# The folding rounds of the small attention's weights, placed between the steps of the state-space layer's end

## The chip, the cores and the metric

The kernel runs as one program on one core of a Trainium2 chip. The metric is the device time of one execution in microseconds (us), as the median of several runs; lower is better. One execution was also recorded by the hardware profiler, which gives every instruction its start, its length and what it waited for.

## The reference, cut to what matters

The reference is a small language model tower: token embedding, a large attention, a mixture-of-experts layer, a state-space layer, and a last block with a small attention (8 heads) and a routed mixture of experts. Each layer is added to the activations `h` (64 x 128 tokens of 128 values). The change concerns the seam between the state-space layer and the last block:

```python
# state-space layer: per path, an exponential decay over time is convolved with the projected input,
# read out again and projected back
h = h + qhd_forward(layernorm(h), input_proj, output_proj, a_log, b_proj, c_proj, ...)
# last block, first half
n = layernorm(x) * ln1_g + ln1_b
q, k, v = n @ wq + bq, n @ wk + bk, n @ wv + bv
x = x + softmax(q k^T / sqrt(dk)) v @ wo + bo
# last block, second half: h2 goes to the router and to the experts
h2 = layernorm(x) * ln2_g + ln2_b
probs = softmax(h2 @ router_w + router_b)
```

The kernel doesn't multiply activations by the gains `ln1_g` and `ln2_g` or add `ln1_b` and `ln2_b` to them. It folds them into the weights once: `wq`, `wk`, `wv` and `router_w` are scaled row by row, and what the biases contribute becomes new bias vectors (`qkv_b`, `router_b`, `ctx_bias`, `router_sum`, `router_ctx`, and eight further columns beside `wo`, `ao_router`). These results depend on weights alone, not on the activations.

## The kernel before

The program is written by hand, one instruction stream for each engine (`sp`, `pool`, `dve`, `act`, `pe`), with explicit semaphores. Each engine executes its own stream in order. There are six phases, 0 to 5. `finish(eng, phase)` drains an engine and counts on `phase_done[phase]`; `enter(eng, phase)` waits until four engines have counted on the phase ahead, so a phase starts only when all four are through with the one before. `pe.wait_ge(sem, n)` holds an engine's stream until a semaphore has reached n.

Eight PSUM banks are used: `A[0..1]`, `B[0..1]`, `C[0..1]`, `D` and `E`. `arena` is one large SBUF tile that every phase cuts up anew.

**Phase 2** is the state-space layer. After its weights are made (which uses banks D and E) and the activations have gone through `run_groups(..., states, ...)` on all engines, a tail of four steps follows, each on data that the step before made:

- step 1: `pe` multiplies `mixer` with `zs` into `A[0]` and `A[1]` (L1693, two matmuls of 512 columns), `dve` copies both to `zm` (L1225);
- step 2: `pe` does 16 matmuls with `decays` into `B[0]` and `B[1]` (L1697), `dve` copies both to `hb` (L1229);
- step 3: `pe` transposes eight blocks of `hb` into bank C (L1702), `act` copies them to `hT` (L1449);
- step 4: for q in 0 to 7 and h in 0 and 1, `pe` does one matmul of 512 columns into `A[h]` or `B[h]` by turns (L1709), and `dve` adds each to the activations `H` (L1235). From q = 2 on the matmul waits for the addition made two values of q earlier.

A matmul of float32 data is two instructions (passes) in the trace; a transpose is one.

**Phase 3** is the small attention. On `dve` and `pe` it begins with the four folding rounds. A round is: `pe` waits on `d_prep_dve`, does one to four small matmuls or transposes into D or E, and counts on `d_prep_pe`; `dve` waits for that, evacuates the banks, scales weights, drains and counts on `d_prep_dve`, which releases the next round. `dve` does two copies first (L1240, L1241). The matmuls are L1718 to L1719, L1721 to L1723, L1725 to L1726 and L1728. `pool` waits for `d_prep_dve` to reach 3 (L641) before it zeroes the tile `vals` (L642), and `act` waits for that and loads the table of the exponential. The six weight tiles that the rounds read were fetched by `sp` at the end of phase 1 (`dw_in`).

Then comes `attend`, a software pipeline over the 64 rows: the first steps on `dve` are the statistics of rows (L1062, L1064), which `pool` turns into factors (L648 to L693); `dve` normalizes a row with them (L1292), and `pe` transposes it (L1742), after which the projections, scores and exponentials follow.

Phases 4 and 5 are the routing and the experts; each waits for the one before.

Of the kernel before, what the change touches and what calls it, by code (L numbers as in the profile page):

```python
# [9 lines left out]
I32 = mybir.dt.int32  # L10
# [5 lines left out]
P = 128  # L16
# [98 lines left out]
def build(nc, io, out, nb, where):  # L115
# [7 lines left out]
    with ExitStack() as ctx:  # L123
# [12 lines left out]
        def const(name, rows=P):  # L136
            a, w = where[name]
            return con[0:rows, a:a + w]
# [176 lines left out]
        def finish(eng, phase):  # L315

            eng.drain().then_inc(phase_done[phase], 1)
# [57 lines left out]
        scaled, bv_all, be2_all = room(2, P), room(P), room(P)  # L375
# [621 lines left out]
        def _(dve):  # L997
# [222 lines left out]
            run_groups(dve, states, groups + 1, peeled=4)  # L1220

# [4 lines left out]
            dve.drain().then_inc(c_dve, 1)  # L1226
            for h in range(2):
                dve.wait_ge(c_pe, 7 + h)
                dve.tensor_copy(hb[:, :, 8 * h:8 * h + 8].rearrange("p b n -> p n b"), B[h][:, 0:nh].rearrange("p (n b) -> p n b", b=nb))  # L1229
            dve.drain().then_inc(c_dve, 1)  # L1230
            for q in range(nb // 8):
                for h in range(2):
                    dve.wait_ge(c_pe, 10 + 2 * q + h)
                    rows = H[:, 8 * q + 4 * h:8 * q + 4 * h + 4, :]
                    dve.tensor_tensor(rows, rows, (A, B)[q % 2][h][:].rearrange("p (b d) -> p b d", b=4), ALU.add).then_inc(c_added, 1)  # L1235
            finish(dve, 2)
# [3 lines left out]
            dve.tensor_copy(named[:, :, P].bitcast(I32), const("token_number"))  # L1240
            dve.tensor_copy(be2_all, be2_col.broadcast_to([P, P]))  # L1241
            dve.drain().then_inc(d_prep_dve, 1)

            dve.wait_ge(d_prep_pe, 1)
            dve.tensor_tensor(qkv_b, qkv_b, D[:, 0:3], ALU.add)
            dve.tensor_tensor(router_b, router_b, D[:, 8:16], ALU.add)
            for w, scale in ((aq, g1_col), (ak, g1_col), (av, g1_col), (router_w, g2_col)):
                dve.tensor_scalar(w, w, scale, None, ALU.mult)
            dve.drain()
            dve.tensor_copy(bv_all, bv_col.broadcast_to([P, P]))  # L1250
            dve.tensor_scalar(bq_neg, bq_col, -DK ** -0.5, None, ALU.mult)
            dve.drain().then_inc(d_prep_dve, 1)
            dve.wait_ge(d_prep_pe, 2)
            dve.tensor_tensor(ctx_bias, D[:, 64:64 + P], bo, ALU.add)
            dve.tensor_copy(aoT, D[:, 192:192 + P])
            dve.tensor_copy(router_sum, D[:, 16:16 + MOE_E])
            dve.drain().then_inc(d_prep_dve, 1)
            dve.wait_ge(d_prep_pe, 3)
            dve.tensor_copy(ctx_biasT, E[:, 0:P])
            dve.tensor_copy(ao_router[:, P:P + MOE_E], D[:, 24:24 + MOE_E])  # L1260
            dve.drain().then_inc(d_prep_dve, 1)
            dve.wait_ge(d_prep_pe, 4)
            dve.tensor_copy(router_ctx, D[:, 32:32 + MOE_E])
            dve.drain().then_inc(d_prep_dve, 1)

# [258 lines left out]
        def _(pe):  # L1524
# [163 lines left out]

            run_groups(pe, states, groups + 1, peeled=4)
            nh = 8 * nb  # L1690
            pe.wait_ge(cz_evac, groups)
            for h in range(2):
                pe.matmul(A[h][:, 0:nh], mixer, zs.rearrange("p n b -> p (n b)")[:, nh * h:nh * h + nh], start=True,  # L1693
                          stop=True).then_inc(c_pe, 1)
            pe.wait_ge(c_dve, 5)
            for n in range(STATES):
                last = pe.matmul(B[n // 8][:, (n % 8) * nb:(n % 8) * nb + nb], decays[:, n, :], zm[:, n, :], start=True, stop=True)  # L1697
                if n % 8 == 7:
                    last.then_inc(c_pe, 1)
            pe.wait_ge(c_dve, 6)  # L1700
# [4 lines left out]
            for q in range(nb // 8):  # L1705
                for h in range(2):
                    if q >= 2:
                        pe.wait_ge(c_added, groups + 2 * (q - 2) + h + 1)
                    pe.matmul((A, B)[q % 2][h][:], hT[:, q, :], back8.rearrange("p b d -> p (b d)")[:, 512 * h:512 * h + 512],  # L1709
                              start=True, stop=True).then_inc(c_pe, 1)  # L1710
            finish(pe, 2)
# [3 lines left out]
            pe.wait_ge(dw_in, 6 * 16)  # L1715
            pe.wait_ge(d_prep_dve, 1)
            for k, w in enumerate((aq, ak, av)):
                pe.matmul(D[:, k:k + 1], w, be1_col, start=True, stop=True)  # L1718
            pe.matmul(D[:, 8:8 + MOE_E], be2_all, router_w, start=True, stop=True).then_inc(d_prep_pe, 1)  # L1719
            pe.wait_ge(d_prep_dve, 2)  # L1720
            pe.matmul(D[:, 64:64 + P], bv_all, ao, start=True, stop=True)  # L1721
            pe.matmul(D[:, 16:16 + MOE_E], const("ones"), router_w, start=True, stop=True)
            pe.transpose(D[:, 192:192 + P], ao, ident).then_inc(d_prep_pe, 1)  # L1723
            pe.wait_ge(d_prep_dve, 3)
            pe.matmul(D[:, 24:24 + MOE_E], aoT, router_w, start=True, stop=True)  # L1725
            pe.transpose(E[:, 0:P], ctx_bias, ident).then_inc(d_prep_pe, 1)  # L1726
            pe.wait_ge(d_prep_dve, 4)
            pe.matmul(D[:, 32:32 + MOE_E], ctx_biasT, router_w, start=True, stop=True).then_inc(d_prep_pe, 1)  # L1728
            pe.wait_ge(d_prep_dve, 5)

# [122 lines left out]
```

## Time and profile before

| | before |
|---|---|
| median of 3 runs | 1872.39 us (1871.69 to 1874.8) |
| the profiled execution's own time | 1870.92 us |
| its span, first to last instruction | 1869.1 us |
| mean granted TensorE clock | 0.928 |
| busy: TensorE, VectorE, ScalarE, GpSimd | 86%, 69%, 62%, 50% of the span |

In the trace PE is TensorE's matmuls, PEld its weight loads, DVE is VectorE, ACT ScalarE, POOL GpSimd; a name with q (DVEq) is the engine's sequencer, where drains and waits stand. "Idle before" is how long an engine stood before an instruction, and the name behind the arrow is what released it. The granted clock is a share of full speed: 1.00 is 2.4 GHz, 0.50 is 1.2 GHz. The profiled execution took 1.8 us more than its span; this part lies outside the first and the last instruction.

### The profile page before, as it was taken

The numbers are of one execution on the slowest core, as the hardware profiler recorded it, in microseconds if no ns is written. First come the engines' busy times: TensorE is split into PE (matmuls) and PEld (weight loads), VectorE is DVE, ScalarE is ACT, GpSimd is POOL, SyncE is SP. The second block draws the span as 40 slices with busy tenths as digits, with TensorE's granted clock in tenths as the row PEclk, the third lists the DMA queues.
The fourth block names the chain that finished last, engine by engine and source line by source line (L and its number), as shares of the span: only waits on it lengthen the run. The fifth ranks groups of instructions, "written<-read, shape, count | busy, mean of one in ns | idle before, by whom it ended". The sixth has DMA issues, their size and how long they took to land.

```text
span 1869.1 us, 43025 instructions
## 1 busy us (share of the span) xinstructions
PE 1602.6 (86%) x10623; PEld 1336.8 (72%) x10624; DVE 1289.2 (69%) x3678; ACT 1151.5 (62%) x3810; POOL 943.0 (50%) x1725
## 2 busy tenths in 40 slices
PE   4999999999999849999999986699999984018887
PEld 2999999999999737767777756477777763017776
DVE  6888888888888686776777766478888856004443
ACT  1666666666666526777777763089999970105554
POOL 2455555555555324444444441147777760755555
PEclk8999999999999959999999998889999995559999
DMA  7800000000000020000000000000000002113330
GB/s 221 88 0 0 0 0 0 0 0 0 0 0 0 2 70 1 1 0 0 0 0 0 0 7 0 0 8 12 17 11 14 15 18 90 48 29 48 49 45 17
DMA packets 53840, 37.90 MB, mean 20 GB/s; under 512 B 10496, under 2 KB 49564, under 8 KB 53556
## 3 DMA queue, kind: packets, MB, share of 16 engines
q1 hardware_dynamic: 41508, 30.99, 7.4%
q0 software_dynamic: 12272, 6.22, 2.5%
q8 instruction: 24, 0.39, 0.1%
q14 instruction: 36, 0.29, 0.1%
HBM read 22.00 MB, written 17.86 MB: 21 GB/s over the span
## 4 chain that ended last, share of the span: by engine, by line
PE 64%; DVE 10%; issue 8%; DVEq 6%; ACT 4%; POOL 3%; POOLq 2%; DMA 1%; SPq 1%; ACTq 0%
PE bank L287 20%; PE bank L1753 6%; PE bank L1558 6%; PE bank L1582 6%; PE bank L1550 6%; PE bank L1773 3%; PE bank L1590 3%; ACT bank L1404 3%; DVE parts L1160 3%; POOL sorted_x L703 2%; PE bank L1765 2%; DVEq L1327 2%; PE bank L1759 1%; DVEq L1332 1%; DVE arena L1144 1%
## 5 line engine op out<-in xcount | busy, mean ns | idle before, releaser
L287 PE MATMUL bank<-parts 128*128 128x512 f32 x2304 | 597.0, 404 | 15.6 <-DVE parts L1160 3.9
L287 PEld LDWEIGHTS bank<-parts 128*128 128x128 f32 x2304 | 415.8, 189 | 141.9 <-DVE parts L1160 60.9
L621 POOL TENSOR_TENSOR parts<-arena,parts 128x512 fp32r<-128x512 f32 x128 | 164.9, 1289 | 223.4 <-ACT parts L1397 223.4
L1404 ACT ACTIVATE bank<-bank,vecT 128x512 f32<-128x512 f32 x256 | 169.5, 662 | 108.9 <-PE bank L287 106.6
L1365 ACT ACTIVATE arena<-bank,small 128x128 f32<-128x128 f32 x512 | 180.3, 378 | 81.1 <-DVE small L1079 81.1
L1464 ACT ACTIVATE arena<-bank,small 128x128 f32<-128x128 f32 x512 | 180.0, 386 | 1.3 <-DVE small L1271 1.3
L715 POOL DMA_INDIRECT out<-arena x71 | 110.2, 1552 | 84.4 <-DVE arena L1343 80.5
L1171 DVE TENSOR_TENSOR bank<-bank,arena 128x512 f32<-128x512 f32 x128 | 89.3, 697 | 83.5 <-ACT bank L1404 83.5
L1372 ACT ACTIVATE arena<-bank 128x512 f32<-128x512 f32 x128 | 76.5, 598 | 111.6 <-PE bank L287 106.7
L1517 ACT ACTIVATE arena<-bank,arena 128x128 f32<-128x128 f32 x284 | 81.2, 369 | 86.1 <-PE bank L1810 86.1
L1753 PE MATMUL bank<-arena 64*128 64x256 f32 x512 | 130.0, 407 | 1.2 <-ACT arena L1464 1.0
L1582 PEld LDWEIGHTS bank<-arena 128*128 128x128 f32 x1024 | 124.1, 191 | 4.9
L1558 PE MATMUL bank<-arena 128*128 128x128 f32 x1024 | 124.9, 275 | 0.9 <-ACT arena L1358 0.9
L1550 PE MATMUL bank<-arena 128*128 128x128 f32 x1024 | 124.8, 275 | 0.0
L1582 PE MATMUL bank<-arena 128*128 128x128 f32 x1024 | 124.5, 275 | 0.0
L1558 PEld LDWEIGHTS bank<-arena 128*128 128x128 f32 x1024 | 119.5, 192 | 1.1 <-issue 1.1
L1550 PEld LDWEIGHTS bank<-arena 128*128 128x128 f32 x1024 | 119.4, 192 | 0.0
L1464 ACT ACTIVATION_READ_ACCUMULATOR arena<-bank,small 128x1 f32 x512 | 116.3, 227 | 0.0
L1365 ACT ACTIVATION_READ_ACCUMULATOR arena<-bank,small 128x1 f32 x512 | 110.9, 217 | 0.0
L1171 DVE TENSOR_TENSOR arena<-bank,arena 128x512 f32<-128x512 f32 x128 | 88.5, 692 | 30.2 <-ACT bank L1404 13.2
L1076 DVE TENSOR_REDUCE small<-bank 128x4 f32<-128x512 f32 x128 | 88.5, 691 | 30.3 <-PE bank L1550 30.3
L1753 PEld LDWEIGHTS bank<-arena 64*128 64x128 f32 x512 | 85.1, 188 | 30.9 <-issue 11.6
(370 smaller groups left out, 3573.5 us busy)
## 6 DMA issues: line engine op xcount, KB each, us to landing
sorted_x<-empty SPq DMA_DIRECT2D x1, 4579.5 KB, 53.2
arena<-sorted_x SPq DMA_DIRECT2D x71, 64.5 KB, 1.8
out<-big SPq DMA_DIRECT2D x16, 256.0 KB, 2.3
wide<-ids_rows SPq DMA_DIRECT2D x3, 896.0 KB, 11.3
big<-in_L_ffn_w SPq DMA_DIRECT2D x1, 2048.0 KB, 9.6
con<-in_constants SPq DMA_DIRECT2D x1, 1681.5 KB, 7.1
out<-arena POOLq DMA_INDIRECT x71
sorted_x<-wide,arena POOLq DMA_INDIRECT x64, 2.3
```

The costliest lines, as they stand in the source:

```text
L287: last = eng.matmul(dst, lhs[a], rhs[b], start=start and k == 0, stop=stop and k == 2)
L621: pool.tensor_tensor(hid_lo[:, c % 4], hid[:, (c // 2) % 2], hid_hi[:, c % 4].bitcast(F32), ALU.subtract).then_inc(lo_even, 1)
L715: pool.indirect_dma_start(out.rearrange("b t d -> (b t) d"), bass.IndirectOffsetOnAxis(ap=tile_token[:, n:n + 1], axis=0), tile_y[:, n, :] ...
L1076: dve.tensor_reduce(mx[:, m], heads4(C[h]), X, ALU.max)
L1171: dve.tensor_tensor(dst.rearrange("p (b d) -> p b d", b=4), ring[c % 4][:].rearrange("p (b d) -> p b d", b=4), w4[:, c, at(4 * g, 4)].unsq ...
L1365: last = act.activation(prob[:, c, :], C[h][:, k * P:k * P + P], ACT.Exp, bias=negm[:, c:c + 1], scale=SCALE, accum_out=rsum[:, c:c + 1])
L1404: act.activation(ring[c % 4][:], ring[c % 4][:], ACT.Gelu, bias=fb1[:, c:c + 1]).then_inc(gelu_done, 1)
L1464: last = act.activation(prob2[:, par % 2, c, :], C[h][:, k * P:k * P + P], ACT.Exp, bias=negm[:, c:c + 1], scale=-1.0, accum_out=rsum2[:, ...
L1550: last = pe.matmul(C[h][:, k * P:k * P + P], wq[:, c, :], gws[:, c, :], start=True, stop=True)
L1558: last = pe.matmul(E[:, 0:P], pts[:, c, :], us[:, (par + 1) % 2, c, :], start=c == 0, stop=c == HEADS - 1)
L1582: last = pe.matmul(A[h][:, k * P:k * P + P], wv[:, c, :], xws[:, c, :], start=True, stop=True)
L1753: last = pe.matmul(C[h][:, 256 * k:256 * k + 256], qT[m, par % 2], km[m, par % 2, 2 * k:2 * k + 2, :].rearrange("p h k -> p (h k)"), start ...
```

## The change

The four rounds leave the start of phase 3 and stand in the tail of phase 2 on both engines. The two first copies of `dve` and their drain follow `run_groups`. Round 1 (`fold_norms`) stands between steps 1 and 2, round 2 (`fold_bias`) between steps 2 and 3, round 3 (`fold_router`) inside step 4 after q = 2 on `pe` and after q = 3 on `dve`, round 4 (`fold_context`) inside step 4 after q = 5 on `pe` and after q = 6 on `dve`. The instructions in each round are the same as before, and so are their banks, D and E. The last wait of `pe` (`d_prep_dve` at 5) is gone; the streams of `pool`, `act` and `sp` aren't edited. The tiles `bv_all` and `be2_all`, which `aoT` and `ctx_biasT` share, lie at new places of `arena` (columns 10640 and 10768), where nothing of phase 2's tail lies; before they lay where phase 2 keeps data of its own.

```diff
-        scaled, bv_all, be2_all = room(2, P), room(P), room(P)
+        scaled = room(2, P)
+        bv_all, be2_all = arena[:, 10640:10640 + P], arena[:, 10768:10768 + P]
 (dve, after run_groups of phase 2)
+            dve.tensor_copy(named[:, :, P].bitcast(I32), const("token_number"))
+            dve.tensor_copy(be2_all, be2_col.broadcast_to([P, P]))
+            dve.drain().then_inc(d_prep_dve, 1)
+            def fold_norms():
+                dve.wait_ge(d_prep_pe, 1)
+                dve.tensor_tensor(qkv_b, qkv_b, D[:, 0:3], ALU.add)
+                dve.tensor_tensor(router_b, router_b, D[:, 8:16], ALU.add)
+                for w, scale in ((aq, g1_col), (ak, g1_col), (av, g1_col), (router_w, g2_col)):
+                    dve.tensor_scalar(w, w, scale, None, ALU.mult)
+                dve.drain()
+                dve.tensor_copy(bv_all, bv_col.broadcast_to([P, P]))
+                dve.tensor_scalar(bq_neg, bq_col, -DK ** -0.5, None, ALU.mult)
+                dve.drain().then_inc(d_prep_dve, 1)
+            def fold_bias():        # waits for d_prep_pe 2: ctx_bias, aoT, router_sum out of D
...
+            def fold_router():      # waits for d_prep_pe 3: ctx_biasT out of E, ao_router out of D
...
+            def fold_context():     # waits for d_prep_pe 4: router_ctx out of D
...
                 dve.tensor_copy(zm...)
             dve.drain().then_inc(c_dve, 1)
+            fold_norms()
...
             dve.drain().then_inc(c_dve, 1)
+            fold_bias()
             for q in range(nb // 8):
...
+                if q == 3:
+                    fold_router()
+                if q == 6:
+                    fold_context()
             finish(dve, 2)
 (pe)
+            def fold_norms():
+                pe.wait_ge(dw_in, 6 * 16)
+                pe.wait_ge(d_prep_dve, 1)
+                for k, w in enumerate((aq, ak, av)):
+                    pe.matmul(D[:, k:k + 1], w, be1_col, start=True, stop=True)
+                pe.matmul(D[:, 8:8 + MOE_E], be2_all, router_w, start=True, stop=True).then_inc(d_prep_pe, 1)
+            def fold_bias():
+                pe.wait_ge(d_prep_dve, 2)
+                pe.matmul(D[:, 64:64 + P], bv_all, ao, start=True, stop=True)
+                pe.matmul(D[:, 16:16 + MOE_E], const("ones"), router_w, start=True, stop=True)
+                pe.transpose(D[:, 192:192 + P], ao, ident).then_inc(d_prep_pe, 1)
+            def fold_router():
+                pe.wait_ge(d_prep_dve, 3)
+                pe.matmul(D[:, 24:24 + MOE_E], aoT, router_w, start=True, stop=True)
+                pe.transpose(E[:, 0:P], ctx_bias, ident).then_inc(d_prep_pe, 1)
+            def fold_context():
+                pe.wait_ge(d_prep_dve, 4)
+                pe.matmul(D[:, 32:32 + MOE_E], ctx_biasT, router_w, start=True, stop=True).then_inc(d_prep_pe, 1)
             for h in range(2):
                 pe.matmul(A[h][:, 0:nh], mixer, zs...)
+            fold_norms()
             pe.wait_ge(c_dve, 5)
...
+            fold_bias()
             pe.wait_ge(c_dve, 6)
...
                     pe.matmul((A, B)[q % 2][h][:], hT[:, q, :], back8...)
+                if q == 2:
+                    fold_router()
+                if q == 5:
+                    fold_context()
             finish(pe, 2)
             enter(pe, 3)
-            (the same four rounds in a row)
-            pe.wait_ge(d_prep_dve, 5)
```

## Rows read from the trace of the kernel before

**Rows 1.** The page: its first line, and the chain that ended last, by engine.

```profile
span 1869.1 us, 43025 instructions
...
PE 64%; DVE 10%; issue 8%; DVEq 6%; ACT 4%; POOL 3%; POOLq 2%; DMA 1%; SPq 1%; ACTq 0%
```

**Rows 2.** Instructions of TensorE in order: start, length, idle before.

```profile
1172.04 1.98 PE L1693 MATMUL bank<-arena 128*128 128x512 f32 x4 [1.19 <-ACT arena L1441]
1174.84 3.79 PE L1697 MATMUL bank<-arena 128*128 128x64 f32 x32 [0.81 <-DVEq L1226]
1179.76 1.58 PE L1702 MATMUL bank<-con,arena 128*128 128x128 f32 x8 [1.13 <-DVEq L1230]
1182.53 16.22 PE L1709 MATMUL bank<-arena 128*128 128x512 f32 x32 [1.20 <-ACTq L1450]
1200.12 0.80 PE L1718 MATMUL bank<-vecT,arena 128*128 128x1 f32 x6 [1.36 <-DVEq L1242]
...
1202.60 0.49 PE L1721 MATMUL bank<-arena 128*128 128x128 f32 x2 [1.45 <-DVEq L1252]
...
1204.06 0.58 PE L1725 MATMUL bank<-arena 128*128 128x8 f32 x2 [0.68 <-DVEq L1257]
...
1205.42 0.59 PE L1728 MATMUL bank<-arena 128*128 128x8 f32 x2 [0.48 <-DVEq L1261]
1212.01 0.45 PE L1742 MATMUL bank<-con,arena 128*128 128x128 f32 x1 [5.99 <-DVE arena L1292]
```

**Rows 3.** Instructions of VectorE in order, from 1170 to 1208 us.

```profile
1170.89 0.75 DVE L1217 TENSOR_TENSOR big<-big,bank 128x256 f32<-128x256 f32 x2 [0.32 <-PE bank L1685]
...
1176.88 1.03 DVE L1229 COPY arena<-bank 128x512 f32<-128x512 f32 x1 [2.12 <-PE bank L1697]
...
1184.64 0.69 DVE L1235 TENSOR_TENSOR big<-big,bank 128x512 f32<-128x512 f32 x1 [4.97 <-PE bank L1709]
...
1190.21 0.69 DVE L1235 TENSOR_TENSOR big<-big,bank 128x512 f32<-128x512 f32 x1 [0.17 <-PE bank L1709]
...
1198.79 0.69 DVE L1235 TENSOR_TENSOR big<-big,bank 128x512 f32<-128x512 f32 x1 [0.17 <-PE bank L1709]
1199.61 0.22 DVE L1240 CAST wide<-con 128x64 int32<-128x64 f32 x1
...
1201.18 0.16 DVE L1245 TENSOR_TENSOR vecT<-vecT,bank 128x3 f32<-128x3 f32 x1 [1.24 <-PE bank L1719]
...
1203.41 0.29 DVE L1254 TENSOR_TENSOR rowsP<-bank,rowsP 128x128 f32<-128x128 f32 x1 [0.90 <-PE bank L1723]
...
1204.98 0.29 DVE L1259 COPY arena<-bank 128x128 f32<-128x128 f32 x1 [1.01 <-PE bank L1726]
...
1206.06 0.17 DVE L1263 COPY small<-bank 128x8 f32<-128x8 f32 x1 [0.72 <-PE bank L1728]
1206.34 0.29 DVE L1062 BATCH_NORM_STATS2 small<-big 128x6 f32<-128x128 f32 x1
...
1208.03 0.18 DVE L1064 BATCH_NORM_AGGREGATE small<-small 128x2 f32<-128x6 f32 x1
```

**Rows 4.** GpSimd and ScalarE in order, at the seam of phases 2 and 3.

```profile
1204.13 0.95 POOL L642 MEMSET arena<- 128x1024 f32 x1 [76.78 <-DVEq L1257]
...
1199.55 1.28 ACT L1455 ACT_TABLE_LOAD   x1 [17.09 <-DVEq L317]
```

**Rows 5.** Weight loads of TensorE in step 4, one of many alike.

```profile
1190.01 0.19 PEld L1709 LDWEIGHTS bank<-arena 128*128 128x128 f32 x1 [0.24 <-issue]
```

**Rows 6.** Stretches: length, TensorE busy (instructions), granted clock, DMA share, GB/s.

```profile
1180.60:1187.40 6.80, 5.60 (x10) 0.53 0.00 0
1187.40:1199.50 12.10, 11.35 (x27) 1.00 0.00 0
...
1204.40:1221.20 16.80, 8.01 (x31) 0.50 0.00 0
...
1224.80:1228.10 3.30, 3.30 (x14) 0.52 0.01 2
```

More of the change, by code:

```diff
@@ L1220, in _ @@
             run_groups(dve, states, groups + 1, peeled=4)
+            dve.tensor_copy(named[:, :, P].bitcast(I32), const("token_number"))
[12 more added lines that the diff above has]
+            def fold_bias():
+                dve.wait_ge(d_prep_pe, 2)
+                dve.tensor_tensor(ctx_bias, D[:, 64:64 + P], bo, ALU.add)
+                dve.tensor_copy(aoT, D[:, 192:192 + P])
+                dve.tensor_copy(router_sum, D[:, 16:16 + MOE_E])
+                dve.drain().then_inc(d_prep_dve, 1)
+            def fold_router():
+                dve.wait_ge(d_prep_pe, 3)
+                dve.tensor_copy(ctx_biasT, E[:, 0:P])
+                dve.tensor_copy(ao_router[:, P:P + MOE_E], D[:, 24:24 + MOE_E])
+                dve.drain().then_inc(d_prep_dve, 1)
+            def fold_context():
+                dve.wait_ge(d_prep_pe, 4)
+                dve.tensor_copy(router_ctx, D[:, 32:32 + MOE_E])
+                dve.drain().then_inc(d_prep_dve, 1)
             nh = 8 * nb
@@ L1235, in _ @@
                     dve.tensor_tensor(rows, rows, (A, B)[q % 2][h][:].rearrange("p (b d) -> p b d", b=4), ALU.add).then_inc(c_added, 1)
+                if q == 3:
+                    fold_router()
+                if q == 6:
+                    fold_context()
             finish(dve, 2)
             enter(dve, 3)
[L1240 to L1264, printed above, removed]
             def attend(j, par):
@@ L1710, in _ @@
                               start=True, stop=True).then_inc(c_pe, 1)
+                if q == 2:
+                    fold_router()
+                if q == 5:
+                    fold_context()
             finish(pe, 2)
             enter(pe, 3)
[L1715 to L1728, printed above, removed]
-            pe.wait_ge(d_prep_dve, 5)
             def attend(j, par):
```

## The prediction

> **What bounds the kernel now.** I read the page first. The span is 1869.1 us and the chain that ended last lies to 64% on TensorE [rows 1]. The chain runs through six phases that wait for one another, so a microsecond saved at a seam reaches the end if the seam itself has only one path. So I went to the seam between phases 2 and 3 in the order of time, engine by engine: TensorE [rows 2], VectorE [rows 3], the two others [rows 4], and the granted clock [rows 6].
>
> The tail of phase 2 is one chain with short holes. TensorE stands 0.81 us ahead of step 2 and 1.13 us ahead of step 3, both times until VectorE has evacuated the banks, and 1.20 us ahead of step 4, until ScalarE has [rows 2]. In step 4 TensorE has no hole: VectorE waits 0.17 us ahead of each addition, so TensorE sets the pace [rows 3]. The ten additions between 1190.21 and 1198.79 follow each other by 8.58 / 10 = 0.858 us, which is one matmul of two passes at 0.429 us.
>
> After the last addition (1198.79 + 0.69 = 1199.48) the folding rounds begin at 1199.61 with L1240, and `attend` begins on VectorE with its first statistics at 1206.34 [rows 3]. In these **6.73 us** TensorE and VectorE wait for each other by turns, and nothing of the attention moves. TensorE's next work is L1742 at 1212.01, released by VectorE's L1292, that is 5.67 us behind the first statistics [rows 2, 3]. So the statistics' start sets all that follows.
>
> **The change, part by part.**
>
> *Removed: 6.73 us.* VectorE goes from the last addition straight to the statistics: they take the place of L1240, 0.13 us behind the last addition. For the gain to hold, the other engines must not be late. GpSimd's zeroing of `vals` (0.95 us) waited 76.78 us, to the end of round 2, and now needs only the phase's start: it ends some 1.0 us into the phase, while VectorE needs from 1206.34 to 1208.03 + 0.18, or 1.87 us, for the statistics that GpSimd needs next [rows 3, 4]. It is hidden, with 0.9 us to spare. ScalarE's table load (1199.55 to 1200.83) ends 1.3 us into the phase, and ScalarE's first work follows the transpose L1742, 5.67 us after the statistics' start: hidden [rows 2, 4]. What is late next is the same chain as before, statistics, factors, normalization, transpose, unchanged in length.
>
> *Two copies and a drain after `run_groups`: 0.* They took from 1199.61 until TensorE's round 1 started at 1200.12, at most 0.5 us [rows 2, 3]. VectorE ends L1217 at 1171.64 and can't do more before TensorE's step 1 (from 1172.04) has filled `A[0]`. Without that cover it would be 0.5.
>
> *Round 1 between steps 1 and 2.* TensorE: eight short passes. Standing alone they took from 1200.12 until VectorE took over at 1201.18, 1.06 us [rows 2, 3]. The hole is 0.81 us. So 1.06 - 0.81 = 0.25 us stick out; less if the first weight load goes beside step 1's last pass, and nothing if all loads overlap; more if the start of step 2's first load is pushed back too. The near row for a packed short pass is step 2 itself, 3.79 / 32 = 0.118 us; eight make 0.95, which sticks out by 0.14. I take **0.2**, bounds 0 and 0.4. Behind it on TensorE's queue stands all of step 2, so VectorE's L1229 moves by the same. VectorE: from 1201.18 until TensorE could start at 1202.60, 1.42 us [rows 2, 3]. It starts at about 1172.04 + 1.98 + 1.0 = 1175.1 and ends at 1176.5; L1229 starts at 1176.88 + 0.2. Hidden with 0.5 us to spare; without that cover each tenth beyond it would be on the path.
>
> *Round 2 between steps 2 and 3: 0.* TensorE from 1202.60 to 1203.41, 0.81 us, against a hole of 1.13. VectorE from 1203.41 to 1204.06, 0.65 us, against 4.97 us in which it waits for step 4's first bank [rows 2, 3]. Bound above: 0.2, if the start of step 3's transposes is disturbed.
>
> *Round 3 inside step 4.* Here TensorE has no hole, so its work is on the path. It is two short passes and one transpose. A packed pass is 0.118; the transpose lies between that and 1.58 / 8 = 0.20 of step 3, I take 0.14. Step 4's weight loads take 0.19 us each and start 0.24 us behind the one before, so they go beside a pass of 0.43 [rows 5]; behind a short pass only part of the next load is covered, 0.1. Sum 2 x 0.118 + 0.14 + 0.1 = 0.48. *Round 4 inside step 4:* two short passes and the same 0.1: 0.34. Together **0.8**. Bound below: 0.5, if the loads pack without a seam. Bound above: the rounds as they stood, 1204.06 to 1204.98 and 0.59, which is 1.5 [rows 2, 3].
>
> The Trainium skill, "TensorE: Matmul & The Clock Gate", sections "LDWEIGHTS (loading the stationary operand)" and "Back-to-back issue gap", makes a load of 128 columns 128 / 1.2 = 107 ns, and a matmul of under 64 columns shorter than that. By it the five passes would cost an estimated 0.53 us instead of 0.8, and the forecast would be lower by 0.3.
>
> VectorE in step 4: round 3 took at most 1205.42 - 1204.98 = 0.44 us, round 4 at most 0.28 (1206.06 to 1206.34) [rows 2, 3]. They stand between additions that leave 0.17 us each. Behind round 3 eight additions are left, 8 x 0.17 = 1.36: caught up. Until then TensorE would notice only if an addition were late by more than the two matmuls that four banks allow, 1.7 us. Behind round 4, two are left: the first is late by 0.28 - 0.17 = 0.11, the second on time. 0 on the path. The rounds' waits are met as well: TensorE asks for VectorE's round 2 only behind q = 2, and for its round 3 behind q = 5, four matmuls or 3.4 us behind q = 3's last bank, where VectorE needs 0.69 + 0.44 = 1.13.
>
> *DMAs:* none is issued or moved, and the weights of `dw_in` were asked for ahead of phase 2. *Queues of `sp` and `pool`:* only GpSimd's zeroing comes earlier.
>
> *The removed wait of TensorE on `d_prep_dve` 5:* TensorE then waits for L1292 anyway. 0.
>
> **Sum.** -6.73 + 0.2 + 0.8 = **-5.7 us**, with bounds -6.2 and -4.6 from the terms. The profiled execution, 1870.92 us of which 1869.1 are its span, would become 1865.2; it lies 1.5 us below the median of the runs, to which I carry the difference: 1872.39 - 5.7 = **1866.7 us**.
>
> **The clock, which the sum leaves out.** The granted clock fell at 1180.6, after TensorE's holes ahead of steps 2 and 3, and was at 0.53 (1.2 GHz for nearly all of it) until 1187.4, then 1.00 (2.4 GHz) [rows 6]. Step 4 took 16.22 us where 32 passes at 0.429 make 13.7: **2.5 us** is what the fall costs there. The rounds fill those holes. In phase 3 the clock is at 1.2 GHz from 1204.4 to 1221.2 and from 1224.8 to 1228.1 [rows 6]. TensorE will stand idle some 6.5 us ahead of its first transpose (0.8 + 5.7), about as long as the 5.99 us in which the clock stayed low before, so I expect that start to be at 1.2 GHz again.
>
> **Rivals.**
>
> *A, the sum (0.60):* 1866.7; by the bounds 1866.2 to 1867.8.
>
> *B, the filled holes keep the clock at 2.4 GHz into step 4 (0.20).* For it: the fall came after two holes, of which round 1 fills one and round 2 most of the other. Against it: the added passes are short, TensorE's hole ahead of step 4 (1.20 us) stays, and in phase 3 the clock fell again at 1224.8, some 3.6 us after it had risen [rows 6]. 1866.7 - 2.5 = 1864.2. The Trainium skill, same page, section "HAM oscillation — how this bites in real kernels", says that pauses between bursts of matmuls let the clock drop and advises to close them. By that rule B would be the likeliest and the time the 1864.2 worked out above.
>
> *C, the attention starts with a longer low stretch (0.12).* The chain's transposes and projections then run at 1.2 GHz for longer. One more stretch such as that of 1224.8 to 1228.1, in which TensorE was busy throughout, costs half of 3.3 us, 1.7; two cost 3.3. 1868.4 to 1870.0. A shorter one would give as much back, so this spreads A on both sides.
>
> *D, the rounds don't fit (0.05).* TensorE and VectorE then wait for each other in step 4 as they did in the old place. Rounds 3 and 4 cost their standing time, 1204.06 to 1206.34 or 2.3 us [rows 2, 3], and round 1 its 0.4: the gain is 6.73 - 2.3 - 0.4 = 4.0. If VectorE's part of round 1 (1.42) sticks out too, 2.6. 1868.4 to 1869.8. Against it: step 4 has four banks of slack.
>
> *E, slower (0.03).* The short passes and their waits amid step 4 keep the clock at 1.2 GHz to its end. 32 passes at 2 x 0.429 make 27.5 us, 11.2 more than 16.22; against the 5.7 gained that is +5.5, 1877.9. It decides from the point at which some 19 of the 32 passes run low: the 6 of before (2.5 / 0.429) and 5.7 / 0.429 = 13 more. Against it: the clock rose at 1187.4 in this very step and stayed [rows 6], and twelve of step 4's passes lie ahead of round 3.
>
> **How the numbers follow.** A change of 0.2%, 3.7 us, is about what a measurement tells from none, so "faster" ends at 1868.6. A and B lie below it, and the short half of C; D and the long half of C lie within 0.2%; E above. Faster 0.84, same 0.13, slower 0.03. The range runs from B with the best bounds, 1864.2 less 0.5 and some of C's give-back, 1863.0, to C's long end, 1869.5. What it leaves out is the rest of C and D, and E.
>
> **What would show it.** L1062 stands some 0.13 us behind the last addition, and step 2 starts at most 0.4 us later behind step 1 than the 0.82 of before (1174.84 less 1172.04 + 1.98). VectorE's rounds 1 and 2 end ahead of the next addition or copy. Step 4 spans 16.2 + 0.8 us at the same clock, or about 14.5 if the clock is kept. GpSimd's zeroing starts with the phase. L1742 is still 5.67 us behind the first statistics. The prediction is wrong if GpSimd or ScalarE becomes the one waited for at the start of phase 3, if the passes in step 4 cost more than 1.5 us, or if the clock falls at other places in phase 3.

## The result and the profile after

| | before | after |
|---|---|---|
| median | 1872.39 us (3 runs) | 1861.63 us (3 runs, 1858.97 to 1861.68) |
| ratio | | 0.9935, 95% interval 0.9912 to 0.9957 |
| profiled execution, its span | 1870.92, 1869.1 | 1858.97, 1857.2 |
| mean granted clock | 0.928 | 0.931 |

By the medians the kernel is 10.8 us faster. 5.7 had been forecast, with a range down to 1863.0; the median lies 1.4 us below it. The direction was right, the size was not. (The ratio compares all the runs and is not the quotient of the two medians: 0.9935 of 1872.39 is 12.2 us. Below, where a gain in us stands behind a ratio, it is worked out from the ratio, and it can differ by about 1 us from the difference of the medians.)

The page after, its first line and the chain by engine, to be read against [rows 1]:

```profile
span 1857.2 us, 43025 instructions
...
PE 63%; DVE 10%; issue 9%; DVEq 6%; ACT 4%; POOL 4%; DMA 1%; POOLq 1%; SPq 1%; ACTq 0%
```

TensorE in the order of time, the counterpart of [rows 2] (L1728, L1733, L1739 and L1746 are steps 1 to 4, L1767 is the attention's first transpose):

```profile
1171.44 1.98 PE L1728 MATMUL bank<-arena 128*128 128x512 f32 x4 [1.19 <-ACT arena L1454]
1173.27 0.72 PE L1706 MATMUL bank<-vecT,arena 128*128 128x1 f32 x6
1173.85 0.37 PE L1707 MATMUL bank<-arena 128*128 128x8 f32 x2
1174.24 3.79 PE L1733 MATMUL bank<-arena 128*128 128x64 f32 x32
...
1179.17 1.09 PE L1739 MATMUL bank<-con,arena 128*128 128x128 f32 x8 [0.58 <-DVEq L1264]
1181.46 5.42 PE L1746 MATMUL bank<-arena 128*128 128x512 f32 x12 [1.20 <-ACTq L1463]
1186.71 0.28 PE L1717 MATMUL bank<-arena 128*128 128x8 f32 x2
1186.86 0.31 PE L1718 MATMUL bank<-con,rowsP 128*128 128x128 f32 x1
1187.00 5.32 PE L1746 MATMUL bank<-arena 128*128 128x512 f32 x12
1192.15 0.28 PE L1722 MATMUL bank<-arena 128*128 128x8 f32 x2
1192.29 3.68 PE L1746 MATMUL bank<-arena 128*128 128x512 f32 x8
1202.49 0.45 PE L1767 MATMUL bank<-con,arena 128*128 128x128 f32 x1 [6.52 <-DVE arena L1305]
```

VectorE, the counterpart of [rows 3]: round 1 between L1258 and L1263, the last additions, and the first statistics (L1063).

```profile
1174.28 0.16 DVE L1228 TENSOR_TENSOR vecT<-vecT,bank 128x3 f32<-128x3 f32 x1
...
1175.46 0.15 DVE L1234 TENSOR_SCALAR small<-vecT 128x1 f32<-128x1 f32 x1
1176.28 1.03 DVE L1263 COPY arena<-bank 128x512 f32<-128x512 f32 x1 [0.67 <-PE bank L1733]
...
1194.90 0.16 DVE L1252 COPY small<-bank 128x8 f32<-128x8 f32 x1
1195.18 1.52 DVE L1270 TENSOR_TENSOR big<-big,bank 128x512 f32<-128x512 f32 x2
1196.83 0.29 DVE L1063 BATCH_NORM_STATS2 small<-big 128x6 f32<-128x128 f32 x1
```

GpSimd's zeroing now starts with the phase, as forecast (compare [rows 4]):

```profile
1196.81 0.95 POOL L643 MEMSET arena<- 128x1024 f32 x1 [69.75 <-DVEq L317]
```

And the clock, for the stretch of steps 1 to 3, step 4, the attention's start and what follows, as in [rows 6]:

```profile
1171.40:1181.40 10.00, 8.22 (x57) 1.00 0.01 2
1181.40:1196.00 14.60, 14.51 (x37) 1.00 0.00 0
1199.90:1220.40 20.50, 15.25 (x56) 0.50 0.01 2
1220.40:1240.00 19.60, 19.39 (x172) 1.00 0.00 1
```

Four things are to be seen. The statistics follow the last addition by 0.13 us (1195.18 + 1.52 = 1196.70, then 1196.83), where they followed by 6.86 before: the seam gave its 6.73. Step 2 starts 0.82 us behind the end of step 1, as before, though round 1 stands between: it cost nothing. Rounds 3 and 4 in step 4 cost 0.5. And the clock stayed at 2.4 GHz (1.00) through step 4, where it had been at 0.53 for the first 5 us: step 4 took 14.5 us with the rounds in it, 16.2 before without them. (That the rounds cost 0.5 is read against a step 4 at full clock without them, which took 14.00 us in **early** below.)

Where the 11.9 us between the two spans went, from the starts of the same instructions in both traces (an output matmul multiplies by `ao_router`; the experts' phase is counted from its first load of sorted rows):

| stretch | before | after | difference |
|---|---|---|---|
| up to step 1 | 1172.04 | 1171.44 | -0.6 |
| step 1 to start of step 4 | 10.49 | 10.02 | -0.5 |
| step 4 | 16.22 | 14.51 | -1.7 |
| end of step 4 to the attention's first transpose | 13.26 | 6.52 | -6.7 |
| from there to the first output matmul (L1759, L1784) | 22.81 | 23.85 | +1.0 |
| rest of the attention | 308.9 | 308.1 | -0.8 |
| routing and scattering | 131.4 | 131.1 | -0.3 |
| experts' phase to the end | 194.0 | 191.7 | -2.3 |

The second to the fourth row are where the change works: -8.9. The fifth, +1.0, is a longer course at the low clock at the attention's start: 20.5 us in one piece, where before it was two pieces with 3.6 us between them [rows 6]. Whether the rest is the change's or chance, the experiments had to say.

### The profile page after: what moved, and what is told of

The parts are those of the page before. It is cut to its first block, busy times and chain, and to the rows that moved or that the text cites. A ratio compares the mean times of both kernels' runs of the same rounds, so it can differ in the third digit from the quotient of the medians.

```text
span 1857.2 us, 43025 instructions
## 1 busy us (share of the span) xinstructions
PE 1594.0 (86%) x10623; PEld 1332.5 (72%) x10624; DVE 1289.4 (69%) x3678; ACT 1150.1 (62%) x3810; POOL 940.9 (51%) x1725
## 4 chain that ended last, share of the span: by engine, by line
PE 63%; DVE 10%; issue 9%; DVEq 6%; ACT 4%; POOL 4%; DMA 1%; POOLq 1%; SPq 1%; ACTq 0%
PE bank L287 20%; PE bank L1778 6%; PE bank L1571 6%; PE bank L1595 6%; PE bank L1563 6%; PE bank L1798 3%; PE bank L1603 3%; POOL sorted_x L704 3%; ACT bank L1417 3%; DVE parts L1161 3%; PE bank L1790 2%; DVEq L1340 2%; PE bank L1784 1%; DVEq L1345 1%; DVE arena L1145 1%
## 5 line engine op out<-in xcount | busy, mean ns | idle before, releaser
L287 PE MATMUL bank<-parts 128*128 128x512 f32 x2304 | 596.1, 404 | 16.2 <-DVE parts L1161 4.1
```

The source lines that it names most:

```text
L287: last = eng.matmul(dst, lhs[a], rhs[b], start=start and k == 0, stop=stop and k == 2)
```

## Experiments

Theory 1: the seam's 6.73, less 0.5, plus 2.7 because filled holes keep the clock up. Theory 2: the seam alone. Theory 3: something behind the seam got faster by itself. After the first four runs came theory 4: in the tail of phase 2 the clock takes one of several courses from run to run, and filling the holes changes how often each comes. "Unread" operations write to bank D or to a free part of `arena`, and nobody reads what they write.

**again**, the changed kernel as it is.

> The changed kernel once more, with more rounds. The gain seen first is 10.8 us (interval 8 to 16). Theory 1 (seam and clock): the rounds' old place, 6.73 us, less 0.5 in step 4, plus 2.7 us because TensorE's clock no longer falls ahead of step 4; 8.9 us faster than before, and the profile shows step 4 in 14.5 us at a granted clock of 1.00. Theory 2 (the seam alone, the rest of the 10.8 was chance of the runs): 6.2 us faster, and step 4 takes 16.7 us in this profile. Theory 3 (something more behind the seam is faster by itself, such as the experts' phase, 2.3 us shorter in the first profile): 10.5 us or more, and the experts' phase is again about 177.5 us, not 179.7.

Measured: median 1861.16 of 5 runs against 1872.17 of 15, ratio 0.9947 (0.9934 to 0.9961), so 9.9 us faster within 7.3 to 12.4 (11.0 by the medians). Step 4 took 14.51 us, with the clock at 1.00 from 1143 to 1201. Theory 2's 6.2 is excluded. The experts' phase, counted as in the table above, took 191.4 us (the expectation counts it from a later instruction).

**fill_only**, the kernel before with unread work in the two holes.

```diff
             (step 1 on pe)
+            (wait for dw_in)
+            for k, w in enumerate((aq, ak, av)):
+                pe.matmul(D[:, 400 + k:401 + k], w, be1_col, start=True, stop=True)
+            pe.matmul(D[:, 408:408 + MOE_E], const("ones"), router_w, start=True, stop=True)
             (step 2 on pe)
+            pe.matmul(D[:, 64:64 + P], const("ones"), ao, start=True, stop=True)
+            pe.matmul(D[:, 16:16 + MOE_E], const("ones"), router_w, start=True, stop=True)
+            pe.transpose(D[:, 192:192 + P], ao, ident)
```

> The kernel before, its rounds in their old place, with seven more TensorE operations whose results nobody reads: four short matmuls between steps 1 and 2, and two matmuls and a transpose between steps 2 and 3. Output unchanged. Theory 1 (filled holes keep the clock): 2.5 to 3 us faster than before though it does more work; step 4 in 13.9 us, step 3 in 1.1 us, clock 1.00 in both. Theory 2 (only the seam counts): 0 to 0.3 us slower than before, step 4 16.2 us, the clock falls at its start.

Measured: 1869.4 against 1872.17, ratio 0.9988 (0.9979 to 0.9997), 2.2 us faster (0.6 to 3.9) with more work in it. Two of its eleven runs took 1873.3 and 1873.6 us, the others at most 1869.8. Its trace shows step 4 without any low stretch:

```profile
1182.99 14.00 PE L1716 MATMUL bank<-arena 128*128 128x512 f32 x32 [1.20 <-ACTq L1450]
```

**early**, the rounds at the start of phase 2, with banks B instead of D and E and with `bv_all` and `be2_all` at other columns; the tail's holes stay open.

```diff
 (dve, state_space_weights)
             dve.drain().then_inc(c_dve, 1)
+            (the two copies, drain)
...
             dve.scalar_tensor_tensor(mixer, ...)
+            (rounds 1 and 2)
             dve.wait_ge(c_pe, 3)
             dve.tensor_copy(state_w, E[:, 0:P + STATES])
+            (round 3)
             dve.wait_ge(c_pe, 4)
             dve.tensor_tensor(back8, ...)
+            (round 4)
 (pe) rounds 1 to 3 ahead of pe.wait_ge(c_act, 2), round 4 ahead of pe.wait_ge(c_dve, 4)
```

> The four rounds stand at the start of phase 2, where TensorE waits for ScalarE's exponentials from 1122.8 to 1128.2; the tail of phase 2 is free of them, and its holes are open. Theory 1: 6.7 us faster than before, 2 us slower than the changed kernel: the clock falls ahead of step 4 as before, 16.2 us for step 4. Theory 2: 6.7 us faster than before and 0.5 faster than the changed kernel, as the rounds in step 4 no longer cost anything.

Measured: 1863.72 against 1872.17, ratio 0.9955 (0.9941 to 0.9968), 8.4 us faster. Its profiled run, the shortest (1859.59), had step 4 in 14.00 us with open holes, which theory 1 rules out; the four others took 1862.81 to 1863.93.

**early_fill**, early with fill_only's unread work.

> The rounds at the start of phase 2 and the seven unread operations in the tail's two holes. Theory 1: 6.7 + 2.7 = 9.4 us faster than before, 0.5 us faster than the changed kernel; step 4 in 13.9 us. Theory 2: 6.5 us faster, the same as with the holes open.

Measured: 1860.43, ratio 0.9941 (0.9927 to 0.9955), 11.0 us faster. Here the profiled run was the longest of five (1864.96; another took 1863.77, the rest at most 1860.43), and in it, holes filled, the clock fell inside step 2: steps 2, 3 and 4 took 4.64, 1.97 and 15.98 us. So theory 1 as stated fell: filling neither makes the clock stay nor does an open hole make it fall. The medians still followed the filling, and the times lay in two groups. That is theory 4.

**before_again**, the kernel before itself.

> The kernel before, run as an experiment, for a second profile of it and as a measure of what the comparison shows of nothing. So far: kernels with open holes had times in two groups some 4 us apart and lay mostly in the upper one (before: 11 of 15 runs at 1871 or more), kernels with filled holes mostly in the lower one. Theory 4 (two courses of the clock, and filling only shifts how often each comes): the profile shows step 4 either in 16.2 us or in 14.0, and the time goes with it; the median is equal to before within 0.1%. Theory 1 (holes open, so the clock always falls): step 4 takes 16.2 us again.

Measured: 1870.29 against 1871.8, ratio 0.9994 (0.9985 to 1.0003). Step 4 took 16.23 us, and the profiled run was 2.7 us shorter than the first one because the experts' phase took 191.4 instead of 194.0 us. So the -2.3 of the table above is not the change's. What differs is a wait of TensorE for nothing that the profile shows, in the first profile of before, with the clock at 0.50 from 1688.8 to 1692.2 behind it (the second line, in the form of [rows 6]):

```profile
1688.47 1.74 PE L1810 MATMUL bank<-arena 128*128 128x128 f32 x8 [1.98 <-issue]
...
1688.80:1692.20 3.40, 3.40 (x19) 0.50 0.25 33
```

**early_again**, early once more.

> The rounds at the start of phase 2 and the tail's holes open, once more: its first profile had step 4 in 14.0 us with the holes open, and was its shortest run. Theory 4: median 1863 to 1864 again, some 8.4 us faster than before, one or two runs of five near 1860, and if the profiled run is one near 1864, step 4 takes 16 us in it. Theory 2 (the clock has no part in it): all runs alike, step 4 14.0 us whatever the time of the run.

Measured: 1862.72, ratio 0.9953 (0.994 to 0.9967); runs of 1858.58, 1861.74, 1862.72, 1863.40 and 1863.60, and again the profiled one was the shortest, with step 4 in 14.00 us.

**early_big**, early with one matmul of 512 columns in each of the three holes.

```diff
+            pe.matmul(D[:], ident, con[:, 0:512], start=True, stop=True)    # behind steps 1, 2 and 3
```

> The rounds at the start of phase 2; in each of the tail's three holes (ahead of steps 2, 3 and 4) one unread matmul of 512 columns, 0.86 us. Theory 4: the clock hardly ever falls in the tail; step 4 14.0 us; every run or all but one in the lower group, 1860 to 1861, median 11 us faster than before, and no more spread than the kernel with small fills. Theory 2: as early, 8.4 us faster, or a little less for the work added.

Measured: 1860.95, ratio 0.9943 (0.9929 to 0.9956), and all five runs between 1860.48 and 1861.42. early's ten runs had spread over 5.4 us; these five spread over 0.9. Step 4 took 14.00 us. With the holes full there is one group, as theory 4 has it. It lies between early's two groups (1858.6 to 1859.6 and 1861.7 to 1863.9), not in the lower one. In the profiled run the tail is that of the lower group (24.0 us from step 1 to the end of step 4), but step 1 starts only at 1174.15, against 1171.68 and 1173.21 in early's two profiles, though the program up to there is the same.

**early_warm**, early_big with five such matmuls at the start of phase 3.

```diff
             enter(pe, 3)
+            for _ in range(5):
+                pe.matmul(D[:], ident, con[:, 0:512], start=True, stop=True)
```

> As early_big, and five unread matmuls of 512 columns more at the start of phase 3, 4.3 us of work in the 6.5 us in which TensorE is idle ahead of the attention's first transpose. Theory 4: the clock is still at 2.4 GHz at that transpose (0.27 to 0.30 us instead of 0.45), the attention reaches its steady pace 1 to 3 us sooner, 12 to 14 us faster than before. If a few such matmuls don't carry the clock over the holes between the attention's first steps: the same as early_big.

Measured: 1858.07 (1857.47 to 1858.47), ratio 0.9927 (0.9913 to 0.994), **13.7 us faster than before, the fastest version**, 3 us below the changed kernel. The trace shows the five matmuls, the first transpose at 0.33 us instead of 0.45, and the clock falling all the same soon after:

```profile
1196.84 4.56 PE L1732 MATMUL bank<-con 128*128 128x512 f32 x10 [0.83 <-DVEq L317]
1202.45 0.33 PE L1745 MATMUL bank<-con,arena 128*128 128x128 f32 x1 [1.05 <-DVE arena L1291]
```

The granted clock (fourth number) in the stretches of the same trace:

```profile
1174.00:1203.00 29.00, 26.34 (x89) 1.00 0.00 0
1203.00:1215.00 12.00, 9.12 (x38) 0.72 0.01 2
```

From the first transpose to the first output matmul it took 21.96 us, against 22.79 in early_big. That is 0.8 of the 2.9 us between the two profiled runs. Another 2.1 lie ahead of step 1 (1172.01 against 1174.15), where the two programs are the same; 1.3 of them are there at 1124 us already. So how much of the 2.9 the five matmuls gave is not shown.

**before_big**, the kernel before with early_big's three matmuls.

> The kernel before, rounds in their old place, with one unread matmul of 512 columns (0.86 us) in each of the three holes of the tail. It measures the clock's part by itself. Theory 4: step 4 in 14.0 us, 2.5 us faster than before, with a spread smaller than that of before. Theory 2 (the clock has no part): the same as before or slower by up to 0.2 us.

Measured: 1867.68 against 1871.3 (29 runs), ratio 0.9982 (0.9973 to 0.9991), 3.4 us faster, by the interval 1.7 to 5.1; eleven runs from 1866.59 to 1869.49, where 29 of before spread from 1867.52 to 1876.08. Step 4 took 14.00 us. This is the effect of the filling measured by itself, without a round moved. Its profiled run was its longest, with 24.41 us at the attention's start where before's first profile had 22.81: filling the tail's holes doesn't settle the clock behind them.

**before_delay**, the kernel before with time added at the seam.

```diff
             enter(dve, 3)
+            for _ in range(5):      # early_delay: 9
+                dve.tensor_tensor(arena[:, 0:512], con[:, 0:512], con[:, 0:512], ALU.add)
+                dve.drain()
```

> The kernel before with five unread additions of VectorE and their drains at the start of phase 3, ahead of the rounds, about 3.7 us. If time at this seam reaches the end one to one: 3.7 us slower than before. If what is gained or lost at the seam is given back or enlarged in the experts' phase (Theory 3, which the 2 us beyond the sum would ask for): 3.7 us slower by some 1 us more or less.

Measured: 1874.81 against 1871.3, ratio 1.002 (1.0011 to 1.0029): 3.7 us slower (2.1 to 5.4). The added work took 3.85 us in the trace. The seam itself grew by more, 5.2 us from the end of step 4 to the first transpose (18.48 against 13.26), because the rounds now ran into the low clock that began at 1204.0 (round 1's first six passes in 1.41 us instead of 0.80), and the attention's start gave 1.0 back (21.83 against 22.81).

**early_delay**, early with the seam's time put back.

> The rounds at the start of phase 2, and nine unread additions of VectorE with drains in their old place, about 6.7 us, so that the attention starts when it did before. By the seam alone: the same time as before, within 0.1%. If something besides the seam's time makes the kernels with moved rounds faster by 2 us (they were 8.4 and 8.7 faster where the seam explains 6.7): 2 us faster than before.

Measured: 1870.6 against 1871.3, ratio 0.9994 (0.9985 to 1.0004), where early had 0.9955 and 0.9953. In the trace the statistics start 6.91 us behind the additions' start:

```profile
1200.07 6.84 DVE L1266 TENSOR_TENSOR arena<-con 128x512 f32<-128x512 f32 x9
1206.98 0.29 DVE L1087 BATCH_NORM_STATS2 small<-big 128x6 f32<-128x128 f32 x1
```

So time at the seam reaches the end about one to one: 3.7 us for 3.85 added in before_delay, and 7.3 to 7.7 for the 6.9 added to early (0.9994 against 0.9955 and 0.9953). The interval of early_delay, 0.7 us slower to 2.8 faster than before, doesn't exclude the 2 us of theory 3; its middle is 1.1.

**rounds_x4**, the changed kernel with the short matmuls of rounds 3 and 4 four times each.

> The changed kernel with the short matmuls of rounds 3 and 4 issued four times each: twelve short passes more inside step 4. At the packed pitch of 0.118 us: step 4 longer by 1.4 us in the profile (15.9 instead of 14.5), and the kernel 1.4 us slower than the changed one. If TensorE's short passes hid behind VectorE's additions: no change. If each cost what it did standing alone (0.3): 3.5 us.

Measured: 1861.48 (six runs, one of 1866.93), ratio 0.9952 (0.994 to 0.9964), within the noise of the changed kernel's 1861.16, so the 1.4 us expected don't show in the time. They do in the trace: step 4 took 15.85 us, 1.34 more than 14.51 for twelve passes, 0.112 each. In the same trace the attention's start took 22.84 us instead of the changed kernel's 23.9, which hides 1.0 of it. Round 3's eight short passes:

```profile
1187.30 0.95 PE L1718 MATMUL bank<-arena 128*128 128x8 f32 x8
```

**Profiles of single runs.** early_look1 and early_look2 are early; before_look, before_look2 and before_look3 are the kernel before; changed_look is the changed one.

> The rounds at the start of phase 2, holes open, for one more profile: eight of its ten runs took 1861.7 to 1863.9 us, and the two profiled so far were the two shortest (1858.6 and 1859.6), both with step 4 in 14.0 us. Theory 4: a run of 1862 us or more has step 4 in about 16 us. If step 4 takes 14.0 us in such a run too, the upper group comes from another place than the tail.

> As the look before this one: step 4 in about 16 us if the run takes 1862 us or more, 14.0 if it takes under 1860.5.

early_look1 took 1863.72 us, a run of the upper group, and early_look2 1859.70. The same kernel in two courses. First early_look1, TensorE's steps 2 to 4:

```profile
1174.81 4.65 PE L1710 MATMUL bank<-arena 128*128 128x64 f32 x32 [0.81 <-DVEq L1251]
1180.59 1.97 PE L1715 MATMUL bank<-con,arena 128*128 128x128 f32 x8 [1.13 <-DVEq L1255]
1183.76 15.97 PE L1722 MATMUL bank<-arena 128*128 128x512 f32 x32 [1.20 <-ACTq L1449]
```

and its clock, at 0.50 from inside step 2 into step 4:

```profile
1177.50:1187.80 10.30, 7.97 (x23) 0.50 0.00 0
```

Then early_look2, the same steps:

```profile
1175.72 3.79 PE L1710 MATMUL bank<-arena 128*128 128x64 f32 x32 [0.81 <-DVEq L1251]
1180.63 1.09 PE L1715 MATMUL bank<-con,arena 128*128 128x128 f32 x8 [1.13 <-DVEq L1255]
1182.92 14.00 PE L1722 MATMUL bank<-arena 128*128 128x512 f32 x32 [1.20 <-ACTq L1449]
```

and its clock, at 1.00 through the whole tail:

```profile
1172.80:1198.00 25.20, 20.86 (x76) 1.00 0.00 0
```

From step 1 to the end of step 4 this is 27.72 us against 24.00, and the attention's start took 24.42 against 22.81: 5.3 us together. The runs differ by 4.0, as early_look1 reached step 1 0.9 us earlier and was 0.4 us shorter in the rest.

> The kernel before, a third profile. Its two so far had step 4 in 16.2 us at 1870.9 and 1868.3 us, and differed by 2.6 us in the experts' phase. Theory 4: step 4 in 16.2 us; a run of 1871 us or more has its excess in the experts' phase or at the attention's start, at a low clock or a stall of TensorE's instruction issue.

> The changed kernel, a third profile: step 4 in 14.5 us at about 1861 us; about 16.7 us if the run takes 1864 us or more.

> The kernel before, once more. Its three profiles (1867.2, 1868.3 and 1870.9 us) lie below its median of 1871.8, all with the clock's fall at 1180, ahead of step 4. In the kernel with moved rounds and open holes a run of the upper group had another course: the fall at 1177.5, in step 2, with 11.75 us from step 1 to step 4, 15.97 for step 4 and 24.4 for the attention's start. If a run of 1871.5 or more shows that course here too, the kernel before loses 2.6 us more by the clock in its usual runs than in its profiles, and 8.0 + 2.6 = 10.6 explains the measured gain. If such a run has the fall at 1180 again, the 2 us lie elsewhere.

> The kernel before for another profile, as in the look before this one: a run of 1871.5 us or more with the clock's fall at 1177.5 and 11.75 us from step 1 to step 4 would show the costlier course in it; the fall at 1180 and 10.5 us in such a run would speak against it.

before_look took 1867.21 us, before_look2 1870.47, before_look3 1868.22, with step 4 in 16.23, 16.03 and 16.30 us, and the clock's fall between 1179.7 and 1180.9. So all five profiles of before show the same course in the tail, and none is of a run above its median. At the attention's start they differ: four took 22.8 us there, before_look2 24.46, because its second low stretch lasted twice as long. First before_look's, then before_look2's:

```profile
1224.40:1227.90 3.50, 3.50 (x14) 0.51 0.01 2
...
1224.10:1231.00 6.90, 6.90 (x28) 0.51 0.00 1
```

That is 1.7 of the 3.3 us by which before_look2 was longer than before_look. changed_look took 1861.30, with step 4 in 14.50 us.

All profiles of the tail together: with the holes open the clock fell in eight of eleven (the five of before, before_delay, early_delay and early_look1; not in early, early_again and early_look2). With the holes filled it fell in one of nine (early_fill; not in the four with the rounds in the tail, nor in fill_only, before_big, early_big and early_warm). The holes aren't all that counts: of the open ones, all six with the rounds in their old place fell, and only two of the five with the rounds at the start of phase 2. What makes that difference wasn't tested.

## Why the prediction was wrong

*The seam, -6.73: right to the hundredth*, and its cover held. GpSimd, ScalarE and the chain behind the first statistics stood as forecast; the first transpose follows the statistics by 1202.49 - 1196.83 = 5.66 us, where 5.67 was said. before_delay and early_delay show, within 2 us, that such time reaches the end.

*Round 1, +0.2: measured 0.* Its first weight load went beside step 1's last pass (L1706 starts at 1173.27, before step 1 ends at 1173.42), and the eight passes were done when VectorE's drain was. *Round 2, 0: right.* VectorE's parts of both rounds ended ahead of the next copy and the next bank.

*Rounds 3 and 4, +0.8: measured 0.5*, that is 14.51 in the changed kernel against 14.00 in early. With 12 passes of 512 columns at 0.429 taken off, round 3 cost 1187.00 - 1181.46 - 5.15 = 0.39 us (0.48 forecast) and round 4 cost 1192.29 - 1187.00 - 5.15 = 0.14 (0.34 forecast). The seam of 0.1 behind each, which the forecast added, isn't to be seen: behind round 3 the next pass of 512 columns starts 0.14 us after the transpose's start, the size forecast for the transpose itself. That is 0.2 of the 0.3; the rest is round 4's two passes. The five loads at 107 ns by the Trainium skill ("TensorE: Matmul & The Clock Gate", section "LDWEIGHTS (loading the stationary operand)") would have made an estimated 0.53, and the trace agrees with its 0.5, as with 0.112 a pass in rounds_x4.

*The step that failed: "The clock, which the sum leaves out".* The sum took it that the clock would fall in the changed kernel where it had fallen before, and gave rival B, that the filled holes keep it up, 0.20. So the clock was a term of nothing in the sum. In all four profiles with the rounds in the tail (first, again, changed_look, rounds_x4) B is what happened, and the tail gained 2.7 us by it. The price of B was right for step 4: 16.22 - 14.00 = 2.2 against 2.5 forecast. It lacked step 3, whose transposes ran partly at 1.2 GHz before (1.58 us, now 1.09), and was taken from one course of one profiled run. before_big measures the filling by itself at 3.4 us, fill_only at 2.2. The argument against B, that the added passes were short and the hole ahead of step 4 stayed, carried little weight: with short passes in the first two holes the clock fell in one profile of six, with passes of 512 columns in all three in none of three. Short passes held it less safely, by the long runs that stayed: 1864.96 and 1863.77 in early_fill, 1865.49 in again, 1866.93 in rounds_x4, two above 1873 in fill_only (only the first was profiled). The Trainium skill's advice to close the pauses between bursts (same page, section "HAM oscillation — how this bites in real kernels") is drawn from a case with waits several times longer than the holes here; carried over to them it pointed the right way as a tendency. As a rule for one run it doesn't hold here: early ran at full clock over open holes in three profiles of four, and early_fill did not over filled ones.

*Rival C* came true in part, and small: the attention's start took 23.9 us instead of 22.8 in the three profiles of the changed kernel, though TensorE reached it after the 6.5 us of idleness foreseen. The sign that the clock would fall at other places in phase 3 was met too. Over all profiles this stretch took between 21.8 and 24.5 us, in before 22.8 or 24.5, so it is not the change's alone.

*The arithmetic now.* -6.7 (seam), +0.5 (rounds), -2.2 and -0.5 (step 4 and step 3 at full clock), +1.0 (attention's start) make -7.9. The three profiled runs of the changed kernel have their middle at 1860.6, the five of before at 1868.3: -7.6. Over the timed runs the gain is 10.8 and 11.0 by the medians, 12.2 and 9.9 by the ratios; again's interval, 7.3 to 12.4, holds 7.9, the first one's, 8.1 to 16.5, just doesn't.

The 2 to 3 us between the trace's 7.9 and the medians go with the clock as well. The record has the mean granted clock of nearly every timed run. In 61 runs of before, time and clock move together (correlation -0.92): the 18 at 0.926, the middle value, have their median at 1871.8 us, the nine at 0.929 or more at 1868.5. The five profiled runs of before had 0.928 to 0.930, more clock than its usual runs. The changed kernel's usual runs had 0.930, and its three profiled ones 0.931. At like clock, 0.929 or 0.930, it took 1861.3 us (five runs), 7.1 less than before; its one run at 0.926 took 1865.5, 6.3 less. So what stays at like clock is about the seam less the rounds, 6.2, and the rest of the gain, 3 to 4 us, is that the kernel before usually runs at 0.926. That the clock makes the time, and not the other way round, is argued from the profiled runs, in which the same instructions take longer where it is low. Where in the program those usual runs lose it stays open, as none was profiled. Half of it can be at the attention's start, as before_look2 shows; a tail with early_look1's course would cost more still (52.1 us from step 1 to the first output matmul without the seam, against 49.5 in before's first profile and 51.2 in before_look2), but no profile of before has it.

## What to carry to other kernels

Work whose inputs are ready early belongs in holes in which another wait already stands, and a chain that nothing covers at a phase's start is worth its full length. Price the holes too: where TensorE waits again and again for about a microsecond, the clock may fall, and whether it does varies from run to run; an unread matmul of 512 columns in each hole narrowed the spread (0.9 us in five runs instead of 5.4 in ten with the rounds moved, 2.9 in eleven instead of 8.6 in 29 without) and took 2 to 4 us off the median. One profile shows one course, so before a term is left out because "it was so in the trace", compare the profiled run's time and granted clock with those of the other runs, and give the other course its weight.

## What the runs showed of the hardware

- The same program over the same holes had its clock fall at 1177.5 in one run and not before 1198 in the next, with 4.0 us between the two.
- The five profiled executions of before took 1867.2 to 1870.9 us at a granted clock of 0.928 to 0.930, while 62 timed ones had their median at 1871.8, at 0.926: the profiled run wasn't a typical one.
- A difference of 0.003 to 0.004 in the mean granted clock went with 3.4 us in the time of the same kernel.
- A short pass of TensorE (8 columns, weights of 128 x 128) costs 0.112 us amid passes of 512 columns.
- Five matmuls of 512 columns in a wait kept the clock up until the attention's first short burst, and from 1203 to 1215, where TensorE was busy for 9.12 of 12 us, it was at 0.72 on average.
